# MoE stage: both layer normalisations and the scores' affine step on ScalarE, the tokens' low part read from PSUM

## The diff under test

- `xt` (the first normalisation) is computed by ACT as scale * z + bias with a bias -mean * rstd. It stands at stage 2 in ACT's list, behind the sum of the tile before; for tile 0 it stands in the last attention block.
- `norm4` is computed by ACT in the same way, columns 0 and 1 at stage 6 and 2 and 3 at stage 7, behind the rounding `hx_high` of the stage before. The last tile's stays on DVE.
- POOL's `rstd` for both gets two more small instructions: the negated mean, and its product with rstd.
- `score` = 0.5 * tanh + 0.5 moves from DVE to ACT, right behind the tanh.
- The low part reads the PSUM bank in place of the copy `xtt`, one stage earlier in DVE's list (3, was 4); the gate product, which overwrites that bank, waits for it.

```diff
+ROUTES = 8
...
+        nm3, nm4 = sb("nm3", [P, HT]), sb("nm4", [P, HT])
...
-        cat_zeroed = sem("cat_zeroed")
+        cat_zeroed, score_done = sem("cat_zeroed"), sem("score_done")
+        nm_step, neg_done = sem("nm_step"), sem("neg_done")
...
                     if g == 0:
                         pe.wait_ge(moe_loaded, 16 * 7)
                     pe.wait_ge(m_read, 3 * g + 1)
+                    pe.wait_ge(xlo_done, g + 1)
                     for t in range(HT):
                         last = nc.tensor.matmul(mbank[:, t * EXPERTS:(t + 1) * EXPERTS], xtt[par][:, t * P:(t + 1) * P], gwt[:],
                                                 start=True, stop=True)
...
                 nc.scalar.activation(hb[c % 2][:], mcb[:], ACT.Identity, bias=cw[:, C_VEC + 2 + c:C_VEC + 3 + c]).then_inc(mlp_drained, 1)
+            def norm3(g):
+
+                act.wait_ge(rstd3_done, g + 1)
+                after(act, f_read, g - 2)
+                for t in range(HT):
+                    last = nc.scalar.activation(xt[g % 3][:, t, :], zt[:, t, :], ACT.Identity, bias=nm3[:, t:t + 1],
+                                                scale=rs3[:, t:t + 1])
+                last.then_inc(xt_done, 1)
+
+            def norm4(g, tiles):
+
+                if 0 in tiles:
+                    after(act, out_stored[g % 2], 16 * (g // 2))
+                    act.wait_ge(rstd4_done, g + 1)
+                for t in tiles:
+                    last = nc.scalar.activation(res[g % 2][:, t, :], z2[:, t, :], ACT.Identity, bias=nm4[:, t:t + 1],
+                                                scale=rs4[:, t:t + 1])
+                if HT - 1 in tiles:
+                    last.then_inc(res_done, 1)
+
             def prepare(g, par, i):
                 act.wait_ge(m_filled, 3 * g + i + 1)
                 if i == 0:
...
                     nc.scalar.copy(xhi[par], mbank[:]).then_inc(xhi_done, 1)
                     nc.scalar.copy(xtt[par][:], mbank[:]).then_inc(m_read, 1)
                 elif i == 1:
-                    after(act, gate_step, 9 * g)
+                    after(act, gate_step, ROUTES * g)
                     nc.scalar.activation(gth[:], mbank[:, 0:HT * EXPERTS].rearrange("p (t e) -> p t e", t=HT), ACT.Tanh,
                                          scale=0.5).then_inc(m_read, 1)
+                    act.wait_ge(m_read, 3 * g + 2)
+                    nc.scalar.activation(score[:], gth[:], ACT.Copy, bias=0.5, scale=0.5).then_inc(score_done, 1)
                 else:
                     nc.scalar.copy(combt[par][:], mbank[:]).then_inc(m_read, 1)
...
             def iteration(n, par, has_a, has_c):
                 for u in range(UNITS):
+                    if not has_a and u == 9:
+                        norm3(0)
                     if u % 4 == 0 and u >= 8:
                         copy_attention(n, u // 4 - 2)
                     if u == 0 and has_c:
...
                         hx_high(STAGES * g + p - 1)
                     if p == 2 and g > 0:
                         sum_out(g - 1)
+                    if p == 2 and g + 1 < MTILES:
+                        norm3(g + 1)
+                    if p in (6, 7) and g > 0:
+                        norm4(g - 1, range(2 * (p - 6), 2 * (p - 6) + 2))
                     if g + 1 < MTILES and p in (3, 4, 8):
                         prepare(g + 1, 1 - par, {3: 0, 4: 1, 8: 2}[p])
                     if STAGES * g + p in TAIL_AT:
...
             def gather(g, par, part):
                 if part == 0:
+                    after(dve, xt_done, g)
                     dve.wait_ge(xin_loaded[par], 16 * (g // 2 + 1))
                     dve.wait_ge(mlp_drained, C_FILLS * (BLOCKS - BATCH + g // 2 + 1))
                     nc.vector.tensor_tensor(zt[:], x[:, g * HT * D:(g + 1) * HT * D].rearrange("p (t f) -> p t f", t=HT), xin[par][:],
...
                     for t in range(HT):
                         last = nc.vector.bn_stats(st3[:, t, :], zt[:, t, :])
                     last.then_inc(st3_done, 1)
-                elif part == 2:
+                else:
                     dve.wait_ge(st3_done, g + 1)
                     for t in range(HT):
                         last = nc.vector.bn_aggr(mv3[:, t, :], st3[:, t, :])
                     last.then_inc(var3_done, 1)
-                else:
-                    dve.wait_ge(rstd3_done, g + 1)
-                    after(dve, f_read, g - 2)
-                    for t in range(HT):
-                        last = nc.vector.tensor_scalar(xt[g % 3][:, t, :], zt[:, t, :], mv3[:, t, 0:1], rs3[:, t:t + 1],
-                                                       ALU.subtract, ALU.mult)
-                    last.then_inc(xt_done, 1)
             def route(g, k):
                 def step(ins, i):
                     ins.then_inc(gate_step, 1)
-                if k > 0:
-                    dve.wait_ge(gate_step, 9 * g + k)
-                if k == 0:
-                    dve.wait_ge(m_read, 3 * g + 2)
-                    step(nc.vector.tensor_scalar(score[:], gth[:], 0.5, 0.5, ALU.mult, ALU.add), 0)
-                elif k == 1:
+                if k > 1:
+                    dve.wait_ge(gate_step, ROUTES * g + k - 1)
+                if k == 1:
+                    dve.wait_ge(score_done, g + 1)
                     step(nc.vector.tensor_tensor(biased[:], score[:], gb[:].unsqueeze(1).to_broadcast([P, HT, EXPERTS]), ALU.add), 1)
                 elif k == 2:
                     for t in range(HT):
...
             def route_end(g, k):
                 if k == 0:
-                    dve.wait_ge(gate_step, 9 * g + 9)
+                    dve.wait_ge(gate_step, ROUTES * (g + 1))
                     nc.vector.reciprocal(winv[:], wsum[:]).then_inc(route_step, 1)
                 elif k == 1:
                     dve.wait_ge(route_step, 3 * g + 1)
...
             def low_part(g, par):
                 dve.wait_ge(xhi_done, g + 1)
                 dve.wait_ge(m_read, 3 * g + 1)
-                nc.vector.tensor_tensor(xlo[par], xtt[par], xhi[par].bitcast(F32), ALU.subtract).then_inc(xlo_done, 1)
+                nc.vector.tensor_tensor(xlo[par], mbank[:], xhi[par].bitcast(F32), ALU.subtract).then_inc(xlo_done, 1)
             def up_mul(g, par, p):
                 e, s = STAGES * g + p, (par + p) % 2
...
-            FIRST = {6: [("gather", 0)], 7: [("gather", 1)], 8: [("gather", 2)], 9: [("gather", 3)], 10: [("low", 0)],
-                     12: [("route", k) for k in range(5)], 13: [("route", k) for k in range(5, 9)],
+            FIRST = {6: [("gather", 0)], 7: [("gather", 1)], 8: [("gather", 2)], 10: [("low", 0)],
+                     12: [("route", k) for k in range(1, 5)], 13: [("route", k) for k in range(5, 9)],
                      14: [("end", k) for k in range(4)]}
-            EARLY = {5: [("route", 0)], 6: [("route", 3)], 7: [("route", 7)]}
-            NEXT = {0: [("gather", 1)], 1: [("gather", 2)], 2: [("gather", 3)], 4: [("low", 0)], 5: [("route", k) for k in range(1, 3)],
+            EARLY = {6: [("route", 3)], 7: [("route", 7)]}
+            NEXT = {0: [("gather", 1)], 1: [("gather", 2)], 3: [("low", 0)], 5: [("route", k) for k in range(1, 3)],
                     6: [("route", k) for k in range(4, 7)], 7: [("route", 8)] + [("end", k) for k in range(4)]}
             LAST = {2: [0], 3: [1], 4: [2]}
...
         @block.gpsimd
         def _(pool):
-            count = [0]
+            count, negs = [0], [0]
+
+            def rstd_neg(ready, g, rs, ve, mv, nm, done):
+
+                pool.wait_ge(ready, g + 1)
+                nc.gpsimd.tensor_scalar(ve[:], mv[:, :, 1], EPS, None, ALU.add).then_inc(ve_done, 1)
+                count[0] += 1
+                nc.gpsimd.tensor_scalar(nm[:], mv[:, :, 0], -1.0, None, ALU.mult).then_inc(neg_done, 1)
+                negs[0] += 1
+                pool.wait_ge(ve_done, count[0])
+                nc.gpsimd.tensor_tensor(rs[:], ve[:], epsneg[:], ALU.pow).then_inc(nm_step, 1)
+                pool.wait_ge(neg_done, negs[0])
+                pool.wait_ge(nm_step, negs[0])
+                nc.gpsimd.tensor_tensor(nm[:], nm[:], rs[:], ALU.mult).then_inc(done, 1)
             def rstd(ready, value, rs, ve, mv, tiles, done):
...
                 rstd(var2_done, 2 * n + half + 1, rs2, ve2, mv2, slice(0, HT), rstd2_done)
             def rstd3(g):
-                rstd(var3_done, g + 1, rs3, ve3, mv3, slice(0, HT), rstd3_done)
+                rstd_neg(var3_done, g, rs3, ve3, mv3, nm3, rstd3_done)
             def rstd4(g):
-                rstd(var4_done, g + 1, rs4, ve4, mv4, slice(0, HT), rstd4_done)
-
-            def norm4(g, t):
-
-                if t == 0:
-                    after(pool, out_stored[g % 2], 16 * (g // 2))
-                    pool.wait_ge(rstd4_done, g + 1)
-                last = nc.gpsimd.tensor_scalar(res[g % 2][:, t, :], z2[:, t, :], mv4[:, t, 0:1], rs4[:, t:t + 1],
-                                               ALU.subtract, ALU.mult)
```

(7 more changed lines are left out.)

## The program it belongs to

```python
x = _layernorm(x + _L0_attn_ref(x, ...), axis=-1)     # 4 x 1024 tokens of 128
x = _layernorm(x + _L0_ffn_ref(x, ...), axis=-1)

def _L0_ffn_ref(x, input_ids, gate_w, gate_b, w13, w2, w13_s, w2_s):
    scores = jax.nn.sigmoid(xt.astype(jnp.float32) @ gate_w.T)
    biased = scores + gate_b
    _, idx = lax.top_k(biased, TOPK)
    w = jnp.take_along_axis(scores, idx, axis=-1)
    w = w / jnp.sum(w, axis=-1, keepdims=True)
    w = w * ROUTE_SCALE
    ...
    def expert_body(y, args):
        w13_e, w2_e, c_e = args
        h = _silu_and_mul(xt @ w13_e.T)
        return (y + c_e[:, None] * (h @ w2_e.T), None)
    y, _ = lax.scan(expert_body, jnp.zeros_like(xt), (w13, w2, comb.T))
    y = y + _silu_and_mul(xt @ w13_s.T) @ w2_s.T
```

## Where the time went without the edit

| | us |
|---|---|
| median of 3 runs | 828.05 (826.81 to 829.17) |
| profiled execution | 828.48 (span 826.7) |
| busy over the span: PE, DVE, ACT, POOL | 776.9, 567.5, 518.4, 182.8 |
| busy from 710 to 740 (30 us): PE, DVE, ACT, POOL | 27.23, 27.70, 14.38, 20.89 |
| start of `cat` (L875) in four tiles in a row | 715.32, 741.46, 767.98, 794.11 |
| gate and up products (6 of L443) start, at the end of the last tile | 806.85, 809.16, 811.47, 813.79 |
| `xt` on DVE, L824 (128x128, x28): mean of one | 0.698 |
| `norm4` on POOL, L1160 (128x128, x28): mean of one | 0.841 |
| `score` on DVE, L837 (128x64, x8): mean of one | 0.976 |
| low part on DVE, L881 (128x512, both operands SBUF): mean of one | 0.938 |
| up product on DVE, L890 (128x512, one operand PSUM): mean of one | 0.682 |
| `gth` on ACT, L600 (128x64), in the tile that starts near 718 | 0.22 |
| `wsel` (L857) starts, in the same tile | 739.31 |

### Its profile

How to read it: one execution, slowest core, us unless ns; L and a number is a source line. 1 busy time by engine, 2 the same in 40 slices (tenths; PEclk the granted TensorE clock), 3 DMA queues, 4 the chain that set the end, 5 groups by cost and what they waited for, 6 DMA issues and landing times.

```text
span 826.7 us, 13306 instructions
## 1 busy us (share of the span) xinstructions
PE 776.9 (94%) x4712; PEld 578.2 (70%) x4712; DVE 567.5 (69%) x1355; ACT 518.4 (63%) x938; POOL 182.8 (22%) x204
## 2 busy tenths in 40 slices
PE   5499999999999999999999999999989998989896
PEld 2366677776777777677777767767766786768674
DVE  4466666587476657747665774766599789998885
ACT  2377686768658666865866686587546544545452
POOL 1010100010010001001000100010244467666675
PEclk9699999999999999999999999999999999999999
DMA  4906005002400500230050035000000000000000
GB/s 124 285 3 153 1 4 134 19 1 67 101 1 5 135 16 5 66 88 26 7 135 14 1 70 161 1 14 1 13 1 0 1 26 27 13 14 26 14 13 27
DMA packets 19874, 37.47 MB, mean 45 GB/s; under 512 B 3040, under 2 KB 3680, under 8 KB 19680
## 3 DMA queue, kind: packets, MB, share of 16 engines
q1 hardware_dynamic: 19808, 36.61, 17.0%
HBM read 9.34 MB, written 2.10 MB: 14 GB/s over the span
## 4 chain that ended last, share of the span: by engine, by line
PE 79%; DVE 11%; ACT 3%; issue 3%; DMA 1%; POOL 1%; SPq 0%; POOLq 0%; DVEq 0%; ACTq 0%
PE ob L322 15%; PE tb L311 15%; PE sc L300 13%; PE mcb L376 7%; PE sc L443 6%; PE mcb L370 5%; PE mcb L358 4%; PE mab L342 3%; DVE pt L897 2%; PE mab L346 2%; PE ob L480 1%; PE ob L483 1%; PE ob L481 1%; PE tb L468 1%; PE mcb L363 1%
## 5 line engine op out<-in xcount | busy, mean ns | idle before, releaser
L699 DVE TENSOR_REDUCE nmax<-sc 128x1 f32<-128x1024 f32 x128 | 156.7, 1224 | 135.4 <-PE sc L300 134.7
L539 ACT COPY pt<-tb 128x512 f32<-128x512 f32 x256 | 151.1, 590 | 142.7 <-PE tb L311 142.0
L311 PE MATMUL tb<-ident,prob 128*128 128x128 f32 x1024 | 161.0, 280 | 5.1 <-ACT pt L539 4.2
L300 PE MATMUL sc<-kst,qst 128*128 128x512 f32 x512 | 152.4, 420 | 9.2 <-DMA qst<-parts 9.2
L311 PEld LDWEIGHTS tb<-ident,prob 128*128 128x128 f32 x1024 | 115.8, 141 | 60.5 <-issue 37.8
L546 ACT ACTIVATE prob<-sc,nmax 128x1024 f32<-128x1024 f32 x128 | 144.9, 1132 | 8.5 <-DVE nmax L699 8.5
L322 PE MATMUL ob<-pt,v 128*64 128x256 f32 x1024 | 138.1, 391 | 1.2 <-ACT att L552 0.4
L1138 POOL TENSOR_SCALAR ve<-mv 128x4 f32<-128x4 f32 x48 | 14.2, 295 | 524.5 <-DVE mv L709 341.3
L300 PEld LDWEIGHTS sc<-kst,qst 128*128 128x128 f32 x512 | 88.4, 193 | 20.9 <-DMA qst<-parts 9.4
L322 PEld LDWEIGHTS ob<-pt,v 128*64 128x64 f32 x1024 | 62.9, 136 | 41.2 <-issue 22.6
L443 PE MATMUL sc<-kst,qst 128*128 128x512 f32 x256 | 80.7, 397 | 0.0
(11 more groups left out here) (140 smaller groups left out, 1107.6 us busy)
## 6 DMA issues: line engine op xcount, KB each, us to landing
qst<-parts SPq DMA_DIRECT2D x64, 256.0 KB, 4.2
kst<-parts SPq DMA_DIRECT2D x64, 128.0 KB, 2.4
xn<-x_in SPq DMA_DIRECT2D x8, 256.0 KB, 2.9
out<-pt SPq DMA_DIRECT2D x8, 256.0 KB, 2.0
x<-x_in SPq DMA_DIRECT2D x3, 512.0 KB, 6.2
cw<-c_w SPq DMA_DIRECT2D x2, 515.0 KB, 5.2
tab<-tables SPq DMA_DIRECT2D x1, 1024.0 KB, 7.2
tab<-moe_w SPq DMA_DIRECT2D x2, 512.0 KB, 5.6
```

Source lines behind the costliest of these rows:

```text
L300: last = nc.tensor.matmul(sc[h][:, kh * HALF:(kh + 1) * HALF], qst[par][h][:, low, qt * P:(qt + 1) * P], kst[par][h][:, kh * HALF:(kh + 1) ...
L311: last = nc.tensor.transpose(tb[:, i * P:(i + 1) * P], prob[h][:, kt * P:(kt + 1) * P], ident[:])
L539: nc.scalar.copy(pt[q % 2][:, h, 4 * fill:4 * fill + 4, (qt % 2) * P:(qt % 2 + 1) * P], tb[:].rearrange("p (k c) -> p k c", c=P)).then_inc ...
L699: nc.vector.tensor_reduce(nmax[:, u % 4:u % 4 + 1], sc[h][:], AX.X, ALU.max, negate=True).then_inc(max_done, 1)
```

## Forecast, written ahead of the run

PE and DVE were taken as nearly full in the MoE stage, so what counts is when `cat` and `z2` come. Sum: 1.5 (six tiles) - 3 (tiles 0, 1) + 3.3 (ends) = +1.8 us on 828.05, forecast 829.9 us, range 818 to 836.

## Timing with the edit

The edit cost 1.9% of the run time.

The change makes the kernel slower: 843.22 us (841.09 to 843.45, four runs) against 827.86 us (four runs) before, ratio 1.0187 with a 95% interval of 1.0174 to 1.0201.

| | tile 0 | 1 | 2 | 3 | 4 | 5 | 6 | end |
|---|---|---|---|---|---|---|---|---|
| before | 626.30 | 661.29 | 690.47 | 716.59 | 742.73 | 769.25 | 795.38 | 826.7 |
| after | 624.62 | 662.02 | 693.02 | 721.29 | 749.32 | 777.26 | 806.47 | 841.6 |
| added since the column before | -1.7 | +2.4 | +1.8 | +2.2 | +1.9 | +1.4 | +3.1 | +3.8 |

The account below looks back on a forecast made before the run.

Parts of the forecast that it names:

- ACT stands about 3.4 us: Stage 6: ACT meets `norm4` right behind the rounding and waits about 3.4 us per tile for POOL's rstd.
- Two normalisations take 0.5 us: Stage 6: after its wait ACT spends 0.5 us on two normalisations, and only then runs stage 7's SiLU.
- Measured from the gate product, `cat` ends about 1.2 us later: Stage 7: DVE's up product waits for the delayed SiLU, so `cat` ends about 1.2 us later per tile.
- `z2` no longer behind `xt` gives back 1.0 us: PE's transpose of `xt`: `z2` no longer queues behind `xt` on DVE, giving back 1.0 us per tile.
- 0.25 us per tile: Net of later `cat` (1.2 us) and earlier `z2` (1.0 us): each tile 0.25 us longer, six times 1.5 us.
- Tiles 0 and 1 gain about 3 us: Tiles 0 and 1, crowded on DVE by the MLP tail, gain about 3 us.
- The last tile and the ends cost 3.3 us: Last SiLU delayed 2.2 us; POOL's extra work there and ACT's wait for tile 0's rstd cost 1.1 us.
- The other side: ACT's stall is absorbed, PE stays fed, the kernel ends near 818 us; faster was given 0.32.
- The gain forecast from relieving DVE: In the case ending near 818 us, each of seven tiles gains 1.5 us.

## Review

### Why the prediction was wrong

The forecast was 829.9 us (818 to 836), slower by 1.8 us; the measured time is 843.22 us, slower by 15.4. The mechanism of the loss was foreseen: ScalarE stands for GpSimd's result, and the routing table `cat` comes late. What followed from it was priced far too low. That the change is slower was forecast with little more conviction (0.39) than that it is faster (0.32), so the direction confirms little. The profiled spans differ by 14.9 us and the forecast's sum by 1.8, 13.1 us apart: 8.9 in tiles 2 to 6, 3.7 up to the end of tile 1, 0.5 behind the last `cat`.

**The main cause.** ScalarE runs its list in order. At stage 6 it now meets `norm4`, which needs GpSimd's reciprocal deviation, and GpSimd starts on that only after a 1.28 us subtraction released by ScalarE's own last instruction, and takes 1.9 us for it. ScalarE stands 3.4 us in each of seven tiles (23.9 us in sum), and stage 7's SiLU, DVE's product, the routing table and TensorE wait behind it. With that normalisation put back on GpSimd and all the rest of the change kept, the kernel took 817.3 us; with nothing added to that but ScalarE's wait at the same place and GpSimd's two small instructions, 838.8 us; with the same normalisation on ScalarE two stages later, 820.7 us; with it at its place but GpSimd's deviation ahead of that subtraction, which leaves 11.2 of the 23.9 us of waits, 827.6 us. By the Trainium skill, page "PSUM — Partial Sum Buffer", section "Engine vs sequencer instructions", the queues of ScalarE, VectorE and GpSimd are strict first-in, first-out. The traces agree: the SiLU behind `norm4` starts 4.85 us behind the start of the rounding, and 1.50 us where nothing stands between them.

**"ACT stands about 3.4 us": right.** Measured 3.44 us in the tile shown.

**"Two normalisations take 0.5 us": mis-sized.** They take 0.88 us. The four for `xt` take 1.65 us.

**"Measured from the gate product, `cat` ends about 1.2 us later": mis-sized.** From the start of the gate-score products to the end of `cat` it was 11.65 us before (731.04 to 742.69) and is 13.54 us after (735.72 to 749.26), 1.9 us later. Of the 0.7 us over the forecast, `norm4` itself is 0.4, and about 0.3 us was won back along the way. The largest part was not in the forecast at all: the routing step `wsel`, 0.68 us before in that tile, takes 1.32 us. The delayed SiLU releases the product of DVE and the rounding of stage 6 together, and so `wsel` now begins with a subtraction on GpSimd (745.21 to 746.51) and ends just behind it; before, it began when such a subtraction (738.62 to 739.92) had 0.6 us left. That GpSimd is what holds it is read from these times; no run took the overlap away.

**"`z2` no longer behind `xt` gives back 1.0 us", and so "0.25 us per tile": this step failed outright, as the forecast had no clock in it.** The gain itself was real: from the end of `cat` to the next gate-score products the kernel before took 14.49 us (716.55 to 731.04), the one with `norm4` on GpSimd 13.17 us (713.15 to 726.32), and the change with discarded products in TensorE's gap, where the clock doesn't fall, 13.16 us (720.92 to 734.08). The change itself took 14.47 us (721.25 to 735.72): the fall of the clock takes the 1.3 us away again. The longer stop for `cat`, 2.92 us for 1.65, went with a fall to 1.2 GHz in each of tiles 2 to 6, where the kernel before had one in one of them. So "0.25 us per tile, six times" was 1.4 to 3.1 us in tiles 2 to 6, 10.4 us in five (beside the tiles that the sum takes apart there are five of them and not six, and 1.2 less 1.0 us is 0.2). With the clock kept up by the discarded products the profiled span was 6.6 us shorter.

**"Tiles 0 and 1 gain about 3 us": wrong in sign.** Together they took 1.6 us more (0.7 with what lies ahead of the MoE stage). Tile 0, which has no `norm4`, gained 0.8 us; tile 1, which has it, lost 2.4. The forecast gave tile 1 the relief of DVE and not the stall: in it ScalarE's 3.4 us hold back `hb` of the MLP tail as well, and TensorE waits for it 2.1 us at 657.88. With `norm4` on GpSimd, with it on ScalarE at stage 8, and with GpSimd's deviation ahead of its subtraction (ScalarE's wait then 1.9 us) that stop is gone; with `norm4` on GpSimd tile 1 gained 1.0 us.

**"The last tile and the ends cost 3.3 us": right.** The end moved 3.8 us further from the last `cat`.

**The other side, "ending near 818 us":** that is nearly what came once the wait was away (817.3 us). The gain forecast from relieving DVE, 1.5 us per tile, was real, 2.0 us; the stall was not absorbed.

### What to carry to other kernels

When an instruction moves to an engine with idle time, look at what it waits for at its new place in that engine's list, and what stands behind it: here 1.7 us of work per tile cost 0.5 us at a place where its input was ready, and 3.9 us where it wasn't. Trace the input's own chain: it ran through an engine that was itself waiting for the instruction just ahead. And where TensorE's stop gets longer, price the clock after it as well as the stop: here the clock was 1.3 of the 3.9 us.

### What the runs showed of the hardware

**VectorE stands while GpSimd subtracts.** Small VectorE instructions with two operands in SBUF end just behind a GpSimd instruction that began before them and overlaps them. Timelines of the kernel after, VectorE and then GpSimd:

```profile
745.26 1.32 DVE L881 TENSOR_TENSOR wsel<-score,pick 128x64 f32<-128x64 f32 x1
...
748.05 1.21 DVE L899 TENSOR_TENSOR cat<-comb,cat 128x64 fp32r<-128x64 f32 x1
```

```profile
745.21 1.30 POOL L1206 TENSOR_TENSOR qst<-pt,qst 128x512 fp32r<-128x512 f32 x1 [2.04 <-ACT qst L695]
747.92 1.26 POOL L1206 TENSOR_TENSOR qst<-pt,qst 128x512 fp32r<-128x512 f32 x1 [1.41 <-ACT qst L695]
```

Both end 0.07 to 0.08 us behind GpSimd. So did `wsel` before the change, which began later in such a subtraction: 739.31 to 739.99, and GpSimd 738.62 to 739.92. In tile 0, where nothing overlaps, this last step of `cat` took 0.22 us, and so it did in tile 1 of the kernel after, where it began 0.08 us ahead of the subtraction. `biased`, of the same shape, took 0.21 us before; after, where it overlaps, 0.61 us. In five of the seven tiles, before as after, the step of `cat` took 1.2 us, 1.0 us more; what the kernel's time would be without the overlap was not tried. By the Trainium skill, page "SBUF — State Buffer", section "Who interferes with whom", VectorE takes its second SBUF input through a port that it shares with GpSimd, and the shared ports work as an exclusive lock. These rows agree with that.

**The clock fell behind stops of under 3 us.** In the change it fell to 0.50 at the stop for `cat`, of 2.90 to 2.92 us, or within 2 us behind it, in each of tiles 2 to 6. In the kernel with GpSimd's deviation ahead of stage 5's subtraction (827.6 us), whose stops were 2.0 to 2.1 us in tiles 3 to 6, it fell in three of the four; in the kernel before, it fell once, behind a stop of 1.65 us, and its other tiles kept 1.00 across stops of the same length. With `norm4` on ScalarE at stage 8 the stops were 1.56 us at most and with `norm4` on GpSimd 1.1 us, and the clock stayed at 1.00 from 689 to 812 us in both. By the Trainium skill, page "TensorE: Matmul & The Clock Gate", section "What's actually happening", a clock gate lets through 1.2 or 2.4 GHz by how busy the array has been recently; the rows show these two levels.
